# One product for the two heads of a pair in the maxima of a causal attention

## The edit

Where a bank holds one head, nothing changes. Where it holds two or four, each pair of heads becomes one product: the stationary side (the queries of the pair) is loaded once, and the moving side is the same piece of both key variants, read as two runs of `width` columns that lie 1024 elements apart. The mask product is as before.

```diff
                         out = max_bank[n % 3]
-                        for at, head in enumerate(heads):
-                            ins = nc.tensor.matmul(out[:, at * width:(at + 1) * width],
-                                                   stack[0:SPLIT, head // 2, cols(qt)],
-                                                   keys[0:SPLIT, head % 2, lo:lo + width],
-                                                   start=at == 0, stop=at == len(heads) - 1 and not masked)
+                        if len(heads) == 1:
+                            ins = nc.tensor.matmul(out[:, 0:width], stack[0:SPLIT, heads[0] // 2, cols(qt)],
+                                                   keys[0:SPLIT, heads[0] % 2, lo:lo + width],
+                                                   start=True, stop=not masked)
+                        else:
+                            for at in range(0, len(heads), 2):
+                                two = out[:, at * width:(at + 2) * width].rearrange("p (h k) -> p h k", k=width)
+                                ins = nc.tensor.matmul(two, stack[0:SPLIT, heads[at] // 2, cols(qt)],
+                                                       keys[0:SPLIT, :, lo:lo + width],
+                                                       start=at == 0, stop=at == len(heads) - 2 and not masked)
                         if masked:
```

## The program it belongs to

```python
k1 = k[:, :, 0, :]
v1 = v[:, :, 0, :]
scores = jnp.einsum('bqhd,bkd->bhqk', q, k1) / jnp.sqrt(jnp.float32(HD))
causal = jnp.tril(jnp.ones((t, t), dtype=bool))
scores = jnp.where(causal, scores, -jnp.inf)
weights = jax.nn.softmax(scores, axis=-1)
attn = jnp.einsum('bhqk,bkd->bqhd', weights, v1)
return attn.reshape(b, t, H * HD) @ wo_w.T + wo_b
```

## Baseline

| | |
|---|---|
| time before, median of 3 | 1478.64 us (1475.19 to 1481.58) |
| the profiled execution's own time | 1483.27 us |
| its span | 1481.6 us |
| mean granted TensorE clock | 0.91 |
| TensorE busy, share of the span | 1285.3 us, 87% |
| VectorE busy | 754.6 us, 51% |
| ScalarE busy | 426.6 us, 29% |
| products of the maxima (L1571) | 384, mean 384 ns, 129.3 us |
| their weight loads | 384, mean 196 ns, 72.7 us |
| reductions of the maxima (L1751) | 304, mean 656 ns, 186.0 us |

### One profiled run, no edit

One profiled execution on the slowest core, in us unless ns is written; L12 is line 12 of the kernel. 1 busy time (PEld: TensorE's weight loads), 2 busy tenths in 40 slices (PEclk: granted clock), 3 DMA queues, 4 the chain that ended last, 5 costly groups with the idle time before them and its releaser, 6 DMA issues. The chain is left out here.

```text
span 1481.6 us, 14589 instructions
## 1 busy us (share of the span) xinstructions
PE 1285.3 (87%) x5314; PEld 843.9 (57%) x5314; DVE 754.6 (51%) x1301; ACT 426.6 (29%) x709; POOL 142.2 (10%) x208
## 2 busy tenths in 40 slices
PE   7999997869799999973565698989999999699998
PEld 4787664324378887763443243444554553388877
DVE  5223323792655554423556563877777642433254
ACT  2122111100221214210221213136656666312141
POOL 0000000490000000001111004000101114000000
PEclk9999998889989999985566699989999999799999
DMA  7110002450066540004000001000000000021001
GB/s 304 43 42 0 0 0 71 196 195 0 5 222 220 208 153 0 1 15 141 1 0 0 0 0 43 1 1 2 1 2 2 3 3 1 24 83 64 21 19 38
DMA packets 18681, 78.82 MB, mean 53 GB/s; under 512 B 3330, under 2 KB 4226, under 8 KB 16452
## 3 DMA queue, kind: packets, MB, share of 16 engines
q1 hardware_dynamic: 18628, 78.13, 14.6%
HBM read 75.76 MB, written 2.10 MB: 53 GB/s over the span
## 5 line engine op out<-in xcount | busy, mean ns | idle before, releaser
L346 PE MATMUL psum<-L_ffn_x,L_ffn_w_up 128*128 128x512 f32 x1200 | 277.1, 394 | 16.2 <-DVE L_ffn_x L475 16.2
L346 PEld LDWEIGHTS psum<-L_ffn_x,L_ffn_w_up 128*128 128x128 f32 x1200 | 228.4, 191 | 64.5 <-issue 16.6
L1751 DVE TENSOR_REDUCE mqa_top<-psum 128x1 f32<-128x512 f32 (+3 forms) x304 | 186.0, 656 | 59.8 <-PE psum L1577 40.1
L1670 ACT ACTIVATE mqa_prob<-psum 128x512 f32<-128x512 f32 x288 | 160.1, 601 | 87.6 <-PE psum L1595 86.7
L363 PE MATMUL psum<-L_ffn_wd,L_ffn_part_h 128*128 128x512 f32 x600 | 141.6, 397 | 7.0 <-DVE L_ffn_wd L298 7.0
L1595 PE MATMUL psum<-mqa_stack,mqa_keys 100*128 100x512 f32 x288 | 132.7, 475 | 4.7 <-DMA mqa_stack<-mqa_rows 3.4
L363 PEld LDWEIGHTS psum<-L_ffn_wd,L_ffn_part_h 128*128 128x128 f32 x600 | 114.3, 192 | 31.6 <-DVE L_ffn_part_h L289 7.8
L1571 PE MATMUL psum<-mqa_keys,mqa_stack 96*128 96x512 f32 (+3 forms) x384 | 129.3, 384 | 2.3 <-DVE mqa_top L1751 1.0
L346 PE MATMUL psum<-L_attn_x,L_attn_w_up 128*128 128x512 f32 x480 | 111.3, 394 | 3.9 <-DVE L_attn_hidden L464 3.9
L346 PEld LDWEIGHTS psum<-L_attn_x,L_attn_w_up 128*128 128x128 f32 x480 | 91.2, 190 | 23.8 <-issue 4.8
L464 DVE TENSOR_TENSOR L_ffn_hidden<-L_ffn_gate,psum 128x512 f32 (+1 forms) x50 | 34.3, 686 | 138.3 <-PE psum L346 138.3
(11 more groups left out here) (237 smaller groups left out, 1611.0 us busy)
## 6 DMA issues: line engine op xcount, KB each, us to landing
L_ffn_stage<-in_L_w SPq DMA_DIRECT2D x25, 768.0 KB, 6.6
L_ffn_z_int<-in_L_z SPq DMA_DIRECT2D x14, 768.0 KB, 4.4
L_ffn_s_all<-in_L_s SPq DMA_DIRECT2D x14, 768.0 KB, 6.1
lora_wo<-in_L_wo SPq DMA_DIRECT2D x8, 1024.0 KB, 4.9
L_attn_stage<-in_L_w SPq DMA_DIRECT2D x10, 512.0 KB, 3.6
L_attn_w_down<-in_L_down SPq DMA_DIRECT2D x1, 2560.0 KB, 24.8
x_feat<-in_x_feat SPq DMA_DIRECT2D x2, 1024.0 KB, 7.1
x_tok<-in_x_tok SPq DMA_DIRECT2D x1, 2048.0 KB, 19.2
```

The costliest lines, as they stand in the source:

```text
L346: ins = nc.tensor.matmul(bank[half][:, :], w_up[:, slot, w_part, at:at + P], x[:, x_part, k, half * HALF:(half + 1) * HALF], start=k == 0 ...
L1670: nc.scalar.activation(prob[:, n % PROBS, :], score_bank[n % 3], ACT.Exp, scale=SCALE)\
L1751: nc.vector.tensor_reduce(top[:, i % 2, lo // HALF, heads[0]:heads[-1] + 1], max_bank[n % 3][:, 0:len(heads) * width] .rearrange("p (h k) ...
```

## A guess before measuring

The prediction took TensorE to bound the causal attention, with VectorE's 0.69 us reduction per bank just below. Savings of 2.6 us (four-head banks) and 0.3 us (two-head banks) took 1478.6 to 1475.7 us, range 1471 to 1481.

## Timing with the edit

New time over old: 0.9966, so close to no change.

The kernel with the change takes 1472.47 us (median of 20 runs, 1470.56 to 1478.14) against 1478.39 us before (20 runs, 1474.76 to 1482.66). The ratio is 0.9966, 95% interval 0.9957 to 0.9976: 5.0 us less, between 3.5 and 6.4 (ratio times 1478.4). The profiled execution took 1473.04 us and spans 1471.3 us.

What follows compares the result with a forecast made beforehand.

Steps and rivals of the forecast that it cites:

- That TensorE bounds the stretch: Causal attention: TensorE runs without a gap, VectorE idles 0.17 us; TensorE's savings shorten the span while steps stay above 0.69 us.
- What a product costs: 16 four-head banks, query tiles 4 and 0: products fall from 0.41 to 0.25 us per bank, saving 2.6 us together.
- The two-head banks: 32 banks of query tiles 5 and 1: one 512-column product replaces two, 0.25 to 0.24 us, saving 0.3 us together.
- The way to the slower side: Paired products' two-piece moving operand read at half speed: 11.5 us more, 1487.2 us; slower by over 0.5% given 0.04.
- The sum: Four-head and two-head banks together: 2.6 + 0.3 = 2.9 us less, 0.2% of 1478.6 us.

## Afterwards

### Why the prediction held the time but was too small: the banks were priced well, the clock behind them was left out

**The main cause.** The change made the kernel 5.0 us faster (ratio 0.9966, 0.9957 to 0.9976). By the stages of the traces 5.2 us are less, in two parts. The first, 2.4 us (223.6 to 221.2 from the first score to the last reduction), is TensorE's own time in the 16 banks of four heads, where two products of 256 columns replace four of 128. The second, 2.8 us, lies behind them, where no instruction was changed: two stretches of 3.4 us at half clock do not come, one in the attention's tail (1.7 us: 61.0 to 59.3 us from the last reduction to the last value product) and one in the last layer (1.1 us between the last value product and the end). That the first goes because the maxima end 2.4 us earlier is shown by two runs, told below; what removes the second is open.

**That TensorE bounds the stretch: right, but for one wait.** It was argued from VectorE's idle time of 0.17 us ahead of a reduction. TensorE's saving per step arrived in full: the step fell from 0.87 to 0.71 us as forecast, and VectorE, with 0.69 us per bank, did not become the bound of a step. Once it did hold TensorE up: a product that transposes VectorE's result from the maxima had no wait before and waited 0.34 us after, which covers what the stretch fell short of the 2.6 us forecast for these banks (2.4 us with the whole change).

**What a product costs: right for the four-head banks.** The forecast took 0.10 us for a product of 128 columns and so 0.16 us less per bank for two of 256 in place of four of 128, 2.6 us in all. With only these banks paired the stretch was 2.2 us shorter and the kernel 3.8 us faster (ratio 0.9974, 0.996 to 0.9989). Made large by the reverse, four products of 128 columns in place of one of 512 in each one-head bank of 512 keys, they took 0.39 us in place of 0.24. The Trainium skill, page "TensorE: Matmul & The Clock Gate", section "LDWEIGHTS (loading the stationary operand)", says that a load takes about the stationary side's columns divided by 1.2, in ns, which makes an estimate of 107 ns for 128 columns and 53 for 64. The distance of 0.10 us between the starts of products of 128 columns is near that; a single load of the queries lasts 0.19 us in the trace, so the measured length of a load is not the page's. In a run in which the four-head banks had only 64 of the 128 queries on the stationary side, the distance was 0.08 us and not near 0.05. So whether a product of 128 columns waits for its load, or for something else too, is not settled.

**The two-head banks: mis-sized, without weight.** 0.01 us for each of 32 banks, 0.3 us, were forecast. With only these banks paired the stretch stayed at 223.6 us and the kernel at 1.0002 of before (0.9991 to 1.0013): the term was 0.0 us. Two products of 256 columns took 0.25 us and one of 512 takes 0.24, so there was next to nothing to save.

**The way to the slower side: it did not come.** The fear was that a moving operand in two pieces 1024 elements apart is read at half speed. The paired product of 512 columns takes 0.24 us to the next one, as a plain one does.

**The sum: the missing term is the clock.** The forecast added up 2.9 us and the measurement has 5.0, with 3.5 to 6.4 as its interval: too small by two fifths. That the time itself, 1472.47 us, lay in the range of 1471 to 1481 us says little for the mechanism: the range is twice as wide as the whole gain. The step that failed was to let the end move only by what the banks save. Behind them the same eight products of an output projection took 5.40 us before and 3.70 us after, since the granted clock was 0.50 for 3.4 us of it before and 1.00 after. The cause of that is when the work comes, and not the pairs: with the whole change in and ten products of 512 columns repeated, the stretch was back at 223.2 us, the projection at 5.40 us and the kernel at 0.9997 of before (0.9982 to 1.0013); with nothing paired but twelve mask products left out, the stretch was 221.8 us, the projection 3.70 us and the kernel at 0.9962 (0.9948 to 0.9975). The last layer's 1.1 us are also a fall of 3.4 us that is gone: the work around it took 11.89 us before and 10.51 after. But with the repeated products they stayed saved although the tail's were lost, so what decides them is open. Why the chip's clock fell at just those times was not tried either; for the tail it is shown that it depends on when the work arrives.

The Trainium skill, the same page, section "What's actually happening", says that the clock passes at half or full rate according to how busy the array has been recently. The trace agrees in the two levels, 0.50 and 1.00. It also shows that equal work ahead does not settle the level: TensorE was busy 14.05 of 16.5 us ahead of the projection in both kernels, and only one of them lost the clock.

### What to carry to other kernels

Price short products by the distance between their starts, not by their columns: where one stationary operand serves two narrow products, make it one, but expect something only from the narrowest: going from 128 columns to 256 paid here, from 256 to 512 it did not. Look in the trace for stretches at half clock behind the change: a shift of 2 us can add or remove one, here worth 1.7 us beside a gain of 2.4. A gain of that kind hangs on when the rest of the kernel runs and may be lost with the next edit, as the ten repeated products showed. And look for waits on the engine that was nearly the bound: one of 0.34 us ate a part of this gain.

### What the runs showed of the hardware that was not expected

- The fall in the tail went with the kernel, by one trace of each. The eight products of the projection took either 5.4 or 3.7 us: 5.39 or 5.40 in the four kernels with a stretch of 223.2 to 223.9 us, 3.70 in the three with 221.2 to 221.8 us (and in the one of 269.4). In the four with 5.4 us the clock fell about 279 us after the first score, although that score came anywhere from 975.3 to 983.4 us. The measured times follow: about as before for those four, 0.9962 to 0.9974 of before for the three with 3.70 us.
- With many short products in place of few long ones the clock stayed low: with every one-head bank of 512 keys split into four, TensorE was busy 20.00 of 20.00 us by the profile and yet had 0.50 from 993 to 1040 us, where the kernel before had a mean of 0.96 over the 71.6 us from its first score. The kernel took 1530.6 us, 52 more than the kernel before it on the same chip, and the longer distances alone had been priced at no more than 33. Split banks later in the same kernel, from 1071 us on, ran at full clock, so short products did not make the clock fall; here they went with its staying low.
- A smaller stationary side did not pay. With 64 columns in place of 128 four products took 0.33 us in place of 0.41, but the next weight load, of 128 columns, started 0.34 us after the mask product and no longer together with it, and the step grew from 0.87 to 1.01 us. The number of columns alone does not do this: behind the transposition of `mqa_shift`, whose stationary side also has 64 columns, the same load starts within 0.01 us. What does is open.
